# Per-batch down products against joint down products of two batches, in a conditioned mix with adapters

## The chip, the cores and the metric

The kernel runs on one core of one Trainium2 chip. The metric is the time on the device in microseconds; of several executions the median counts. The engines are TensorE (PE, matrix products; PEld its weight loads), VectorE (DVE), ScalarE (ACT), GpSimd (POOL) and SyncE (SP, which here issues all DMAs).

## What is computed

There are 64 batches of x, each 128 channels by 2048 positions in float32. Every batch has a mixing matrix of 128 x 128, chosen among 16 by its condition, and an adapter of rank 16, chosen among 8.

```python
# x (64,128,2048); condition (64,), adapter_ids (64,); W (16,128,128); A (8,2048,16); B (8,16,2048)
x = x + einsum('bct,bcd->bdt', x, W[condition])
Bx = einsum('bni,bri->bnr', x, B[adapter_ids])        # ALPHA / RANK = 1
out = einsum('bnr,bor->bno', Bx, A[adapter_ids])
return x + out
```

## The kernel before

The identity is added to the chosen matrix, so that the mixed batch y comes from one product. It is made transposed, positions on the partitions: 16 chunks of 128 positions, each the product of an x chunk (as the weights) with w_sel (128 columns), float32. Four chunks are a group and fill one PSUM bank of 512 columns (`mix`, L288 to L300); the trace has two records for every float32 product, so a group is 8 records. ScalarE copies each bank to y_sb (`keep`, L417 to L423). Three banks take turns; the last group of a body of four batches has bank 1 by the line `bank_of[-1] = 1`.

The down product (`down`, L302) contracts the positions with b_sel, 16 columns of weights for each of 16 chunks. Four chunks at a time run in four column strips of the array, by `tile_position=(0, Q * t)`, and leave four partial sums in part_cols. VectorE copies them to SBUF (`keep_part`, L493). `total` (L315) adds the strips and spreads the 16 values over 128 partitions by one float32 product with spread. `split_v` (L497 to L509) cuts the result into three bf16 terms, laid out on the partitions, with four VectorE operations, each waiting for the one before. Then the up product (`up`, L325, bf16, 16 chunks of 128 columns, four banks of up_ps) needs a_sel, a copy of the adapter's stacked A terms that VectorE makes (`pick_a`, L514), and the up_ps banks free, that is `z_done` of the batch before. `finish` (L518) adds y_sb and up_ps into z, over 2048 columns, and SyncE stores z. The last two batches are finished bank by bank (L574 to L580).

The order is written out by hand on each engine. TensorE's loop has 15 bodies of four batches after four batches written out; in a step of batch b it mixes group 0, does the down of b - 1, the up of b - 2, group 1, the total of b - 1, and groups 2 and 3 (`step`, L356). VectorE's step does the finish of b, the split of b + 1, a pick and the part copy of b + 2. GpSimd selects w and b for each batch into two buffers each (`select_w`, `select_b`); w waits until the mixing two batches earlier is done, b until the down two batches earlier is. SyncE alternates one load of x (which waits for the mixing of the batch whose slot it takes, four slots) and one store (which waits for `z_done`). In the beginning A is split and turned on TensorE (`turn`), and the turned tiles are copied by VectorE and ScalarE (`stack`).

```python
        part_cols, v_cols = v_ps[:, 0:D], v_ps[:, D:2 * D]
```

Of the kernel before, what the change touches and what calls it, by code (L numbers as in the profile page):

```python
# [33 lines left out]
BF16 = mybir.dt.bfloat16  # L34
# [6 lines left out]
def cond_mix_adapter_kernel(nc, x, condition, adapter, mix_w, up_a, down_b, out):  # L41
# [13 lines left out]
    BODIES = N // SLOTS  # L55
    LEAD = SLOTS + 2
# [24 lines left out]
    with ExitStack() as ctx:  # L81
# [28 lines left out]
        part_sb = sb("part_sb", [P, D])  # L110
        v_first = sb("v_first", [P, D], BF16)
        v_rest = sb("v_rest", [P, D])
        v_second = sb("v_second", [P, D], BF16)
        v_terms = [sb(f"v_terms{s}", [P, D], BF16) for s in range(2)]
# [5 lines left out]
        part_cols, v_cols = v_ps[:, 0:D], v_ps[:, D:2 * D]  # L120
# [29 lines left out]
        a_ready_act = sem("a_ready_act")  # L150
# [74 lines left out]
        def _(pool):  # L225
# [47 lines left out]
            select_b(0, 0)  # L273
            select_b(1, 1)
            for b in range(2, SLOTS):
                first_w(b)
                select_b(b, b % 2)
            pool.wait_ge(w_loaded, 16)
            with pool.Fori(1, BODIES) as i:
                for k in range(SLOTS):  # L280
                    select_w(i * SLOTS + k, k % 2)
                    select_b(i * SLOTS + k, k % 2)
# [4 lines left out]
        def _(pe):  # L287
# [14 lines left out]
            def down(b, k):  # L302
# [3 lines left out]
                wait(pe, v_step, 3 * b - 1)  # L306
                for q in range(CHUNKS // TILES):
                    for t in range(TILES):
                        c = q * TILES + t
                        last = nc.tensor.matmul(part_cols[Q * t:Q * t + R, :], b_sel[k % 2][:, c * R:(c + 1) * R],  # L310
                                                y_sb[k][:, c * D:(c + 1) * D], start=(q == 0),
                                                stop=(q == CHUNKS // TILES - 1), tile_position=(0, Q * t))
                last.then_inc(part_made, 1)

            def total(b):  # L315

                pe.wait_ge(part_kept, b + 1)
# [3 lines left out]
            def up_chunk(k, c):  # L321
                return nc.tensor.matmul(up_ps[:, c * D:(c + 1) * D], a_sel[k % 2][:, c * P:(c + 1) * P],  # L322
                                        v_terms[k % 2][:, :], start=True, stop=True)

            def up(b, k, picks=None):  # L325
                pe.wait_ge(v_split, b + 1)
                pe.wait_ge(a_ready, b if picks is None else picks)
                wait(pe, z_done, b)
                for c in range(CHUNKS):
                    last = up_chunk(k, c)  # L330
                last.then_inc(up_made, 1)

# [63 lines left out]
            up(0, 0, 1)
            down(2, 2)
            mix(3, 3, 2)
            mix(3, 3, 3)
            total(2)  # L400
            pe.wait_ge(a_ready_act, 1)
            up(1, 1, 1)
# [13 lines left out]
        def _(act):  # L416
# [18 lines left out]
            act.wait_ge(adapter_loaded, 16)  # L435
            adapter_1 = act.value_load(adapter_sb[0:1, 1:2], min_val=0, max_val=ADAPTERS - 1)
# [34 lines left out]
            act.wait_ge(part_made, N)  # L471
# [3 lines left out]
        def _(dve):  # L475
# [17 lines left out]
            def keep_part(b):  # L493
                dve.wait_ge(part_made, b + 1)
                nc.vector.tensor_copy(part_sb[:, :], part_cols).then_inc(part_kept, 1)  # L495

            def split_v(b, s):  # L497
# [10 lines left out]
                nc.vector.scalar_tensor_tensor(out=v_terms[s][:, :], in0=v_second[:, :], scalar=minus_v2[:, 0:1],  # L508
# [28 lines left out]
            adapters = [adapter_of(b) for b in range(SLOTS)]  # L537
# [9 lines left out]
            split_v(0, 0)  # L547
# [8 lines left out]
            keep_part(2)
            pick_a(adapters[2], 0)
            split_v(2, 0)
            finish(1, 1, 0)
            pick_a(adapters[3], 1)  # L560
            keep_part(3)
            for b in range(2, SLOTS):
                step(b, b, 0)
            with dve.Fori(1, BODIES - 1) as i:
                for k in range(SLOTS):
                    step(i * SLOTS + k, k, i * 16)
            step(N - 4, 0, 16 * (BODIES - 1))
# [42 lines left out]
```

## Time and profile before

| what | value |
|---|---|
| three timed runs | 404.6, 407.81 and 408.7 us, median 407.81 |
| profiled execution | span 404.4 us, 14375 instructions; no time of its own apart from the span is given |
| TensorE busy | 386.0 us, weight loads 363.3 |
| VectorE, ScalarE, GpSimd busy | 300.0, 163.2 and 63.3 us |
| clock of TensorE | granted in full, mean 0.996 |
| DMA | 137.64 MB, mean 341 GB/s |

The profile is one execution. Times in it are us from its first instruction. A row of the timeline gives start, duration, engine, line, operation, tile written <- tiles read, shapes, the count of records merged in the row, and in brackets how long the engine stood idle before and who released it. Durations of matmuls are modelled and overlap, so lengths of phases are read from one phase's start to the next's.

### The profile page before, as it was taken

To read this page: it belongs to the slowest core of one execution; us is meant where nothing else is said; L and a number is where in the kernel's file an instruction comes from. 1 tells how busy PE (TensorE), PEld (TensorE's weight loads), DVE (VectorE), ACT (ScalarE), POOL (GpSimd) and SP (SyncE) were. 2 spreads that over 40 slices of the span, in tenths; PEclk is the share of its full clock that TensorE was granted. 3 is DMA by queue.
4 is the path that set the end of the run, shared out by engine and by line. 5 is a ranking of instruction groups with operands and counts; after the bars stand their busy time and mean duration, and the time that the engine had idled before them with its cause. 6 is when DMAs were issued, how large, how long until landed. Compare 5 with 4: busy or idle time off the path is not lost.

```text
span 404.4 us, 14375 instructions
## 1 busy us (share of the span) xinstructions
PE 386.0 (95%) x5376; PEld 363.3 (90%) x5376; DVE 300.0 (74%) x478; ACT 163.2 (40%) x269; POOL 63.3 (16%) x150
## 2 busy tenths in 40 slices
PE   3899989999999999999999999999999999999992
PEld 3798889999999999999999999999999999999982
DVE  0977777787778777877786777778777877777785
ACT  1675333344334334433443343344334433443440
POOL 1711111111111111111111111111111111111100
PEclk9999999999999999999999999999999999999998
DMA  6984899999999999999999999999999999999837
GB/s 213 421 335 178 307 310 293 370 363 357 370 361 350 340 387 353 348 372 360 361 369 349 355 360 351 362 357 370 378 356 333 350 369 370 359 331 390 356 156 260
DMA packets 20607, 137.77 MB, mean 341 GB/s; under 512 B 2292, under 2 KB 2804, under 8 KB 4340
## 3 DMA queue, kind: packets, MB, share of 16 engines
q1 hardware_dynamic: 20596, 137.64, 94.3%
q8 instruction: 6, 0.10, 0.1%
q14 instruction: 5, 0.04, 0.0%
HBM read 70.52 MB, written 67.11 MB: 340 GB/s over the span
## 4 chain that ended last, share of the span: by engine, by line
PE 89%; DVE 3%; POOL 2%; DMA 2%; issue 1%; SPq 1%; ACT 0%; DVEq 0%; POOLq 0%
PE y_ps L297 55%; PE v_ps L310 15%; PE up_ps L322 15%; PE v_ps L318 4%; DMA w_first<-in_mix_w 1%; POOL spread L266 1%; DVE a_terms L521 1%; PE up_ps L351 1%; DVE a_terms L579 1%; ACT a_stack L433 0%; DVE a_sel L516 0%; DMA cond_sb<-in_condition 0%; SPq L176 0%; DVE v_rest L502 0%; POOLq L233 0%
## 5 line engine op out<-in xcount | busy, mean ns | idle before, releaser
L297 PE MATMUL y_ps<-w_sel,x_sb 128*128 128x128 f32 x2048 | 256.2, 279 | 6.4 <-POOL w_sel L241 6.3
L297 PEld LDWEIGHTS y_ps<-w_sel,x_sb 128*128 128x128 f32 x2048 | 241.6, 194 | 7.2 <-issue 7.0
L422 ACT COPY y_sb<-y_ps 128x512 f32<-128x512 f32 x256 | 150.3, 587 | 222.8 <-PE y_ps L297 222.7
L521 DVE TENSOR_TENSOR a_terms<-y_sb,up_ps 128x2048 f32<-128x2048 f32 x62 | 141.9, 2289 | 50.1 <-PE up_ps L322 50.1
L322 PEld LDWEIGHTS up_ps<-v_terms,a_sel 128*128 128x128 bf16 x1024 | 57.5, 98 | 16.3 <-issue 13.6
L322 PE MATMUL up_ps<-v_terms,a_sel 128*128 128x128 bf16 x1024 | 68.3, 220 | 3.2 <-DVE v_terms L508 2.3
L310 PE MATMUL v_ps<-y_sb,b_sel 128*16 128x128 f32 x2048 | 68.5, 274 | 1.4 <-issue 1.2
L229 POOL TENSOR_TENSOR w_sel<-w_all,ident 128x128 f32<-128x128 f32 x60 | 27.5, 458 | 208.1 <-PE y_ps L297 207.8
L310 PEld LDWEIGHTS v_ps<-y_sb,b_sel 128*16 128x16 f32 x2048 | 50.3, 96 | 9.4 <-issue 1.8
L516 DVE COPY a_sel<-a_stack 128x2048 bf16 x63 | 43.0, 683 | 0.6 <-ACT a_stack L433 0.6
L235 POOL COPY b_sel<-b_all 128x256 f32 x64 | 26.8, 419 | 102.1 <-PE v_ps L310 101.1
L495 DVE COPY part_sb<-v_ps 128x128 f32<-128x128 f32 x63 | 18.4, 291 | 29.6 <-PE v_ps L310 29.4
L508 DVE SCALAR_TENSOR_TENSOR v_terms<-v_second,minus_v,v_rest 128x128 bf16<-128x128 bf16 x64 | 27.2, 425 | 2.3
L318 PE MATMUL v_ps<-part_sb,spread 128*128 128x128 f32 x128 | 25.0, 277 | 0.5 <-ACT part_sb L472 0.4
L502 DVE SCALAR_TENSOR_TENSOR v_rest<-v_first,minus_v,v_ps 128x128 f32<-128x128 bf16 x64 | 22.2, 348 | 2.3
L318 PEld LDWEIGHTS v_ps<-part_sb,spread 128*128 128x128 f32 x128 | 19.4, 192 | 1.0 <-ACT part_sb L472 0.7
L505 DVE CAST v_second<-v_rest 128x128 bf16<-128x128 f32 x64 | 17.2, 269 | 2.2
L500 DVE CAST v_first<-v_ps 128x128 bf16<-128x128 f32 x64 | 18.2, 284 | 0.7 <-PE v_ps L318 0.6
L351 PE MATMUL up_ps<-ident_bf,a_terms 128*128 128x128 bf16 x128 | 7.8, 219 | 1.3 <-POOL spread L266 1.3
L351 PEld LDWEIGHTS up_ps<-ident_bf,a_terms 128*128 128x128 bf16 x128 | 7.4, 98 | 1.5 <-POOL spread L266 1.5
L433 ACT COPY a_stack<-up_ps 128x1024 bf16<-128x1024 bf16 x8 | 7.7, 1016 | 1.8 <-PE up_ps L351 1.8
L480 DVE CAST a_terms<-a_all 128x1024 bf16<-128x1024 f32 x2 | 1.5, 762 | 8.7 <-DMA a_all<-in_up_a 8.7
(29 smaller groups left out, 36.7 us busy)
## 6 DMA issues: line engine op xcount, KB each, us to landing
x_sb<-in_x SPq DMA_DIRECT2D x63, 1024.0 KB, 8.3
out_z<-a_terms SPq DMA_DIRECT2D x62, 1024.0 KB, 10.1
out_z<-a_terms SPq DMA_DIRECT2D x8, 256.0 KB, 3.0
a_all<-in_up_a SPq DMA_DIRECT2D x2, 512.0 KB, 7.0
b_all<-in_down_b SPq DMA_DIRECT2D x1, 1024.0 KB, 10.2
w_all<-in_mix_w SPq DMA_DIRECT2D x1, 1024.0 KB, 14.8
x_sb<-in_x SPq DMA_DIRECT2D x1, 768.0 KB, 4.2
w_first<-in_mix_w SPq DMA_DIRECT2D x4, 64.0 KB, 7.2
```

Source lines behind the costliest of these rows:

```text
L229: nc.gpsimd.tensor_tensor(w_sel[s][:, :], w_all[:, bass.ds(which * D, D)], ident[:, :], ALU.add).then_inc(w_ready, 1)
L235: nc.gpsimd.tensor_copy(b_sel[s][:, :], b_all[:, bass.ds(which * (CHUNKS * R), CHUNKS * R)]).then_inc(b_ready, 1)
L297: last = nc.tensor.matmul(y_ps[bank_of[n]][:, j * D:(j + 1) * D], x_sb[k][:, c * P:(c + 1) * P], w_sel[k % 2][:, :], start=True, stop=True)
L310: last = nc.tensor.matmul(part_cols[Q * t:Q * t + R, :], b_sel[k % 2][:, c * R:(c + 1) * R], y_sb[k][:, c * D:(c + 1) * D], start=(q == 0) ...
L318: nc.tensor.matmul(v_cols, spread[:, :, :].rearrange("p j r -> p (j r)"), part_sb[:, :], start=True, stop=True).then_inc(v_made, 1)
L322: return nc.tensor.matmul(up_ps[:, c * D:(c + 1) * D], a_sel[k % 2][:, c * P:(c + 1) * P], v_terms[k % 2][:, :], start=True, stop=True)
L351: last = nc.tensor.transpose(stack_ps[a % 2][:, c * P:(c + 1) * P], a_terms[:, a * CHUNKS + c, :, :].rearrange("p j r -> p (j r)"), ident_ ...
L422: nc.scalar.copy(y_sb[k][:, g * BANK:(g + 1) * BANK], y_ps[bank_of[k * GROUPS + g]][:, :]).then_inc(y_kept, 1)
L502: nc.vector.scalar_tensor_tensor(out=v_rest[:, :], in0=v_first[:, :], scalar=minus_v1[:, 0:1], in1=v_cols, op0=ALU.mult, op1=ALU.add).then ...
L508: nc.vector.scalar_tensor_tensor(out=v_terms[s][:, :], in0=v_second[:, :], scalar=minus_v2[:, 0:1], in1=v_rest[:, :], op0=ALU.mult, op1=AL ...
L516: nc.vector.tensor_copy(a_sel[s][:, :], a_flat[:, bass.ds(which * T, T)]).then_inc(a_ready, 1)
L521: nc.vector.tensor_tensor(z_sb[k], y_sb[k][:, :], up_ps[:, :], ALU.add).then_inc(z_done, 1)
```

## The change

Two batches form a pair. The two downs follow each other and write the two halves of part_cols, now 256 columns; one part copy, one total of 256 columns and one split serve both. v_terms has one buffer of 256 columns in place of two of 128. The two ups follow in the next pair's mixing: the first after that pair's fifth group, the second after its eighth. In VectorE's step the first finish stands at the beginning and the second at the end. ScalarE no longer makes the pick of batch 1. At the start the first pair's downs are done together after group 0 of batch 2, and at the end the last pair's two downs, total, split, ups and finishes all follow the loop.

```diff
-        part_cols, v_cols = v_ps[:, 0:D], v_ps[:, D:2 * D]
+        part_cols, v_cols = v_ps[:, 0:2 * D], v_ps[:, 2 * D:4 * D]
...
-            def select_b(b, s):
+            def select_b(b, s, pair):
                 which = pool.value_load(adapter_sb[0:1, bass.ds(b, 1)], min_val=0, max_val=ADAPTERS - 1)
-                wait(pool, part_made, b - 1)
+                wait(pool, part_made, pair)
...
-            def down(b, k):
+            def down(b, k, p, side):
                 pe.wait_ge(y_kept, GROUPS * (b + 1))
                 pe.wait_ge(b_ready, b + 1)
-                wait(pe, v_step, 3 * b - 1)
+                if side == 0:
+                    wait(pe, v_step, 3 * p - 1)
+                cols = slice(side * D, (side + 1) * D)
...
-                last.then_inc(part_made, 1)
+                if side == 1:
+                    last.then_inc(part_made, 1)
...
-            def step(b, k, landed):
+            def step(b, k, p, landed):
                 mix(b, k, 0, landed)
-                down(b - 1, (k - 1) % SLOTS)
-                up(b - 2, (k - 2) % SLOTS)
+                down(b - 2, (k - 2) % SLOTS, p - 1, 0)
+                down(b - 1, (k - 1) % SLOTS, p - 1, 1)
                 mix(b, k, 1)
-                total(b - 1)
+                total(p - 1)
                 mix(b, k, 2)
                 mix(b, k, 3)
+                mix(b + 1, k + 1, 0, landed)
+                up(b - 2, 0, p - 1)
+                for g in range(1, GROUPS):
+                    mix(b + 1, k + 1, g)
+                up(b - 1, 1, p - 1)
...
-            def step(b, k, stored):
-                which = adapter_of(b + 2)
-                finish(b, k, stored)
-                split_v(b + 1, (k + 1) % 2)
-                pick_a(which, k % 2)
-                keep_part(b + 2)
+            def step(b, k, p, before, now):
+                which = [adapter_of(b - 2), adapter_of(b - 1)]
+                finish(b - 3, (k - 3) % SLOTS, before)
+                keep_part(p - 1)
+                pick_a(which[0], 0)
+                split_v(p - 1)
+                pick_a(which[1], 1)
+                finish(b - 2, (k - 2) % SLOTS, now)
...
-            up_by_bank(N - 2, SLOTS - 2)
-            down(N - 1, SLOTS - 1)
-            total(N - 1)
-            up_by_bank(N - 1, SLOTS - 1)
+            down(N - 2, SLOTS - 2, PAIRS - 1, 0)
+            down(N - 1, SLOTS - 1, PAIRS - 1, 1)
+            total(PAIRS - 1)
+            up_by_bank(N - 2, 0, PAIRS - 1)
+            up_by_bank(N - 1, 1, PAIRS - 1)
```

TensorE, the first batch of a loop body before: mixing (y_ps, with the bank's number), down and total (v_ps) and up (up_ps).

```order
L297 MATMUL y_ps0<-w_sel0,x_sb0 128x128 x4
L79 ISA
L310 MATMUL v_ps<-y_sb3,b_sel1 16x128 x16
L327 REGISTER_ALU
L322 MATMUL up_ps<-v_terms0,a_sel0 128x128 x16
L297 MATMUL y_ps1<-w_sel0,x_sb0 128x128 x4
L318 MATMUL v_ps<-part_sb,spread 128x128
L79 REGISTER_ALU
L297 MATMUL y_ps2<-w_sel0,x_sb0 128x128 x4
L79 REGISTER_ALU
L297 MATMUL y_ps0<-w_sel0,x_sb0 128x128 x4
```

The same place after the change begins with both downs:

```order
L297 MATMUL y_ps0<-w_sel0,x_sb0 128x128 x4
L304 ISA
L80 ISA
L312 MATMUL v_ps<-y_sb2,b_sel0 16x128 x16
L312 MATMUL v_ps<-y_sb3,b_sel1 16x128 x16
L297 MATMUL y_ps1<-w_sel0,x_sb0 128x128 x4
L321 MATMUL v_ps<-part_sb,spread 128x256
L80 REGISTER_ALU
L297 MATMUL y_ps2<-w_sel0,x_sb0 128x128 x4
```

and goes on with the second group of three, in which the first up stands, to the second up:

```order
L297 MATMUL y_ps0<-w_sel0,x_sb0 128x128 x4
L292 REGISTER_ALU
L80 ISA
L297 MATMUL y_ps1<-w_sel1,x_sb1 128x128 x4
L80 REGISTER_ALU
L325 MATMUL up_ps<-v_terms,a_sel0 128x128 x16
L80 REGISTER_ALU
L297 MATMUL y_ps2<-w_sel1,x_sb1 128x128 x4
L297 MATMUL y_ps0<-w_sel1,x_sb1 128x128 x4
L80 REGISTER_ALU
L297 MATMUL y_ps1<-w_sel1,x_sb1 128x128 x4
L325 MATMUL up_ps<-v_terms,a_sel1 128x128 x16
```

The downs have moved together, the up has moved from behind the down to behind the first group of the second batch, and the other up behind its last.

TensorE, the last batch of a body before; y_ps1 is written, then the total, y_ps2 and y_ps1 again:

```order
L310 MATMUL v_ps<-y_sb2,b_sel0 16x128 x16
L322 MATMUL up_ps<-v_terms1,a_sel1 128x128 x16
L79 REGISTER_ALU
L297 MATMUL y_ps1<-w_sel1,x_sb3 128x128 x4
L318 MATMUL v_ps<-part_sb,spread 128x128
L297 MATMUL y_ps2<-w_sel1,x_sb3 128x128 x4
L79 REGISTER_ALU
L297 MATMUL y_ps1<-w_sel1,x_sb3 128x128 x4
```

After the change:

```order
L297 MATMUL y_ps0<-w_sel1,x_sb3 128x128 x4
L325 MATMUL up_ps<-v_terms,a_sel0 128x128 x16
L80 REGISTER_ALU
L297 MATMUL y_ps1<-w_sel1,x_sb3 128x128 x4
L297 MATMUL y_ps2<-w_sel1,x_sb3 128x128 x4
L80 REGISTER_ALU
L297 MATMUL y_ps1<-w_sel1,x_sb3 128x128 x4
L325 MATMUL up_ps<-v_terms,a_sel1 128x128 x16
```

Between the two groups that write y_ps1 only the group of y_ps2 is left.

VectorE at the end of the program, before; y_sb2 and y_sb3 are batches 62 and 63, v_terms their splits, a_sel1 the last pick:

```order
L500 CAST v_first<-v_ps 128x128
L502 SCALAR_TENSOR_TENSOR v_rest<-v_first,minus_v1,v_ps 128x128
L505 CAST v_second<-v_rest 128x128
L508 SCALAR_TENSOR_TENSOR v_terms0<-v_second,minus_v2,v_rest 128x128
L516 ISA
L516 COPY a_sel1<-a_stack 128x2048
L579 TENSOR_TENSOR a_terms<-y_sb2,up_ps 128x512 x4
L500 CAST v_first<-v_ps 128x128
L502 SCALAR_TENSOR_TENSOR v_rest<-v_first,minus_v1,v_ps 128x128
L505 CAST v_second<-v_rest 128x128
L508 SCALAR_TENSOR_TENSOR v_terms1<-v_second,minus_v2,v_rest 128x128
L579 TENSOR_TENSOR a_terms<-y_sb3,up_ps 128x512 x4
```

After the change:

```order
L517 TENSOR_TENSOR a_terms<-y_sb1,up_ps 128x2048
L512 ISA
L512 COPY a_sel0<-a_stack 128x2048
L512 ISA
L512 COPY a_sel1<-a_stack 128x2048
L496 CAST v_first<-v_ps 128x256
L498 SCALAR_TENSOR_TENSOR v_rest<-v_first,minus_v1,v_ps 128x256
L501 CAST v_second<-v_rest 128x256
L504 SCALAR_TENSOR_TENSOR v_terms<-v_second,minus_v2,v_rest 128x256
L568 TENSOR_TENSOR a_terms<-y_sb2,up_ps 128x512 x4
L568 TENSOR_TENSOR a_terms<-y_sb3,up_ps 128x512 x4
```

There is one split, behind both picks, and the eight bank additions of the last two batches follow it.

## Rows read from the trace of the kernel before

**Rows 1.** The page, part 1: busy us, share of the span, instructions

```profile
PE 386.0 (95%) x5376; PEld 363.3 (90%) x5376; DVE 300.0 (74%) x478; ACT 163.2 (40%) x269; POOL 63.3 (16%) x150
```

**Rows 2.** Timeline of one batch in the loop, TensorE (down, ups, mixing, total, mixing)

```profile
200.47 1.07 PE L310 MATMUL v_ps<-y_sb,b_sel 128*16 128x128 f32 x32
...
201.03 0.51 PE L310 MATMUL v_ps<-y_sb,b_sel 128*16 128x128 f32 x12
...
201.47 1.07 PE L322 MATMUL up_ps<-v_terms,a_sel 128*128 128x128 bf16 x16
...
202.38 1.11 PE L297 MATMUL y_ps<-w_sel,x_sb 128*128 128x128 f32 x8
...
203.32 0.39 PE L318 MATMUL v_ps<-part_sb,spread 128*128 128x128 f32 x2
...
203.55 2.84 PE L297 MATMUL y_ps<-w_sel,x_sb 128*128 128x128 f32 x24
...
206.32 1.07 PE L310 MATMUL v_ps<-y_sb,b_sel 128*16 128x128 f32 x32
```

**Rows 3.** Timeline of the same batch, VectorE and ScalarE: part copy, finish, bank copy

```profile
201.61 0.29 DVE L495 COPY part_sb<-v_ps 128x128 f32<-128x128 f32 x1 [0.25 <-PE v_ps L310]
...
202.65 2.29 DVE L521 TENSOR_TENSOR a_terms<-y_sb,up_ps 128x2048 f32<-128x2048 f32 x1 [0.75 <-PE up_ps L322]
...
203.52 0.59 ACT L422 COPY y_sb<-y_ps 128x512 f32<-128x512 f32 x1 [2.35 <-PE y_ps L297]
```

**Rows 4.** Timeline of the start, to the first body of the loop

```profile
21.20 2.05 PE L297 MATMUL y_ps<-w_sel,x_sb 128*128 128x128 f32 x16
...
28.78 1.95 PE L351 MATMUL up_ps<-ident_bf,a_terms 128*128 128x128 bf16 x32
...
29.87 1.93 ACT L433 COPY a_stack<-up_ps 128x1024 bf16<-128x1024 bf16 x2 [0.31 <-PE up_ps L351]
...
32.02 0.69 DVE L516 COPY a_sel<-a_stack 128x2048 bf16 x1 [0.56 <-ACT a_stack L433]
...
36.17 2.05 PE L297 MATMUL y_ps<-w_sel,x_sb 128*128 128x128 f32 x16
...
38.06 0.39 PE L318 MATMUL v_ps<-part_sb,spread 128*128 128x128 f32 x2
...
38.29 1.06 PE L322 MATMUL up_ps<-v_terms,a_sel 128*128 128x128 bf16 x16
...
39.18 1.11 PE L297 MATMUL y_ps<-w_sel,x_sb 128*128 128x128 f32 x8
...
39.73 2.28 DVE L521 TENSOR_TENSOR a_terms<-y_sb,up_ps 128x2048 f32<-128x2048 f32 x1
...
42.15 1.05 PE L322 MATMUL up_ps<-v_terms,a_sel 128*128 128x128 bf16 x16 [0.87 <-DVE a_terms L521]
...
54.89 0.49 PE L310 MATMUL v_ps<-y_sb,b_sel 128*16 128x128 f32 x9 [1.21 <-issue]
```

**Rows 5.** Timeline of the end: last mixing, last down, split, up, finish

```profile
390.64 1.95 PE L297 MATMUL y_ps<-w_sel,x_sb 128*128 128x128 f32 x16
...
394.52 1.07 PE L310 MATMUL v_ps<-y_sb,b_sel 128*16 128x128 f32 x32
...
396.49 0.29 DVE L500 CAST v_first<-v_ps 128x128 bf16<-128x128 f32 x1
...
397.88 1.07 PE L322 MATMUL up_ps<-v_terms,a_sel 128*128 128x128 bf16 x16 [1.42 <-DVE v_terms L508]
...
398.38 2.48 DVE L579 TENSOR_TENSOR a_terms<-y_sb,up_ps 128x512 f32<-128x512 f32 x4 [0.56 <-PE up_ps L322]
```

**Rows 6.** DMA: page's GB/s by slice, loads to landing, one window (engines' busy, PEclk, share, GB/s)

```profile
GB/s 213 421 335 178 307 310 293 370 363 357 370 361 350 340 387 353 348 372 360 361 369 349 355 360 351 362 357 370 378 356 333 350 369 370 359 331 390 356 156 260
...
x_sb<-in_x SPq DMA_DIRECT2D x63, 1024.0 KB, 8.3
...
200.00:250.00 50.00, 50.00 (x717) 47.01 (x717) 37.54 (x62) 19.65 (x34) 7.51 (x18) 1.00 1.00 360
```

More of the change, by code:

```diff
@@ L55, in cond_mix_adapter_kernel @@
     BODIES = N // SLOTS
+    PAIRS = N // 2
     LEAD = SLOTS + 2
@@ L109, in cond_mix_adapter_kernel @@
         minus_v2 = sb("minus_v2", [P, 1])
[L110 to L114, printed above, removed]
+        part_sb = sb("part_sb", [P, 2 * D])
+        v_first = sb("v_first", [P, 2 * D], BF16)
+        v_rest = sb("v_rest", [P, 2 * D])
+        v_second = sb("v_second", [P, 2 * D], BF16)
+        v_terms = sb("v_terms", [P, 2 * D], BF16)
         y_ps = [ctx.enter_context(nc.psum_tensor(f"y_ps{i}", [P, BANK], F32)) for i in range(Y_BANKS)]
@@ L338, in up_by_bank @@
                     for c in range(4 * g, 4 * g + 4):
-                        last = up_chunk(k, c)
+                        last = up_chunk(side, c)
                     last.then_inc(up_made, 1)
@@ L377, in _ @@
             turn(1)
-            down(0, 0)
             mix(2, 2, 0, 16)
+            down(0, 0, 0, 0)
+            down(1, 1, 0, 1)
             mix(2, 2, 1)
@@ L389, in _ @@
             turn(7)
-            down(1, 1)
             mix(3, 3, 0, 16)
-            total(1)
-            mix(3, 3, 1)
             pe.wait_ge(stacked_dve, ADAPTERS)
             pe.wait_ge(stacked_act, ADAPTERS)
[L396 to L402, printed above, removed]
-            with pe.Fori(1, BODIES) as i:
-                for k in range(SLOTS):
-                    step(i * SLOTS + k, k, i * 16 + 16)
-            up_by_bank(N - 2, SLOTS - 2)
-            down(N - 1, SLOTS - 1)
-            total(N - 1)
-            up_by_bank(N - 1, SLOTS - 1)
+            up(0, 0, 0)
+            for g in range(1, GROUPS):
+                mix(3, 3, g)
+            up(1, 1, 0)
+            with pe.Fori(1, BODIES) as i:
+                for half in range(2):
+                    step(i * SLOTS + 2 * half, 2 * half, i * 2 + half, i * 16 + 16)
+            down(N - 2, SLOTS - 2, PAIRS - 1, 0)
[3 more added lines that the diff above has]
+            up_by_bank(N - 1, 1, PAIRS - 1)
         groups_of = {term: [j for j in range(TERMS) if A_TERM[j] == term] for term in (1, 2, 3)}
@@ L506, in split_v @@
                 dve.wait_ge(v_step, 3 * b + 3)
-                nc.vector.scalar_tensor_tensor(out=v_terms[s][:, :], in0=v_second[:, :], scalar=minus_v2[:, 0:1],
+                nc.vector.scalar_tensor_tensor(out=v_terms[:, :], in0=v_second[:, :], scalar=minus_v2[:, 0:1],
                                                in1=v_rest[:, :], op0=ALU.mult, op1=ALU.add).then_inc(v_split, 1)
@@ L546, in _ @@
             stack(3)
[L547 removed]
+            split_v(0)
             for a in range(4, ADAPTERS):
@@ L552, in _ @@
             pick_a(adapters[0], 0)
-            keep_part(1)
-            split_v(1, 1)
+            pick_a(adapters[1], 1)
             finish(0, 0, 0)
[L556 to L567, printed above, removed]
-            last = adapter_of(N - 1)
+            step(SLOTS, 0, 2, 0, 0)
+            step(SLOTS + 2, 2, 3, 0, 16)
+            with dve.Fori(2, BODIES) as i:
+                step(i * SLOTS, 0, i * 2, i * 16 - 16, i * 16 - 16)
+                step(i * SLOTS + 2, 2, i * 2 + 1, i * 16 - 16, i * 16)
+            last = [adapter_of(b) for b in range(WHOLE, N)]
             finish(N - 3, 1, 16 * (BODIES - 1))
-            split_v(N - 2, 0)
-            pick_a(last, 1)
+            pick_a(last[0], 0)
+            pick_a(last[1], 1)
+            split_v(PAIRS - 1)
             for b in range(WHOLE, N):
-                if b == N - 1:
-                    split_v(b, 1)
                 dve.wait_ge(z_stored[b % SLOTS], 16 * (BODIES - 1))
```

50 lines of the change are left out of this document (22 added, 28 removed).

## The prediction

> **What bounds the kernel now.** I began with the page's busy line: TensorE works 386.0 of 404.4 us [rows 1]. A busy TensorE can still hide waits, so next came the timeline of one batch in the middle of the loop [rows 2]: a down phase starts at 200.47, the ups at 201.47, one mix group at 202.38, the total at 203.32, three mix groups at 203.55, the next down at 206.32. That is 5.85 us a batch, and nothing stands idle for another engine. So inside the loop time falls only if TensorE's own sequence gets shorter. The same rows price the pieces. 24 mix records take 2.84 us and 2 records of the total 0.39, so a record costs (2.84 - 0.39)/22, about 0.112, and a group of 8 records 0.895. Three groups would be 2.685, but the down comes 2.77 after they begin: entering a down costs 0.09. The group after the ups takes 0.94, so leaving the bf16 ups costs 0.05. In a down, 20 of 32 records start in 201.03 - 200.47 = 0.56 us: rounds of four at 0.11, eight rounds 0.88, and the phase takes 1.00, so leaving it costs 0.12. Where mixing follows a down directly, 16 records take 38.06 - 36.17 = 1.89 instead of 1.79 [rows 4]: 0.10.
> Then I read the other engines for their lateness [rows 3], then start and end. At the start TensorE enters its loop at 39.18, waits 0.87 for a finish at 42.15 and has a hole of 1.21 at 54.89 that no engine releases [rows 4]. The loop's last mixing ends at 390.64 + 1.79 = 392.43 [rows 5]; 392.43 - 39.18 = 353.25 against 60 x 5.85 = 351.0, so holes cost about 2.3: the finish 0.9, the rest 1.4. From 392.43 to the end are 11.9 us in which TensorE mostly waits for VectorE's splits and finishes.
> The span is 404.4; no separate time of that execution is given, but the lowest of the three timed runs is 404.6, their median 407.8. I make the sum on the span and carry its difference to the median. A run here can be told from no change at about 1%, 4.1 us.
>
> **The loop, per pair.** The arithmetic stays: 64 mix records, 32 downs, 32 ups, and totals over 256 columns in all. What changes is how often TensorE turns from one kind to another. Before: 2 x 5.85 = 11.70. After, in the new order: a mix group after an up and before a down 0.895 + 0.05 + 0.09 = 1.035; two downs without a seam 1.00 + 0.88 = 1.88; a group after a down 0.995; the total at twice the width 0.23 + 0.21 = 0.44 (its stream doubles, only the small fixed part of two records goes); three groups 2.685; the up 38.29 to 39.18, 0.89 [rows 4]; three groups after it 2.735; the second up 0.89. Sum 11.55, so 0.15 less a pair, 4.5 us over 30 pairs. Bounds of the joined down: at the very best the seam saves the whole 0.21 of entry and exit and mixing after a down costs no more than after an up, 6 us in all; at the worst a seam with fresh waits costs as much as an entry and the gain is 1.8 us. I take 4.5, since every phase of the sum has its own row.
>
> **New waits in the loop.** (a) The last group of a four-batch body writes bank 1, which was used two groups earlier. Before, the total stood between; now the two groups are adjacent bar one. ScalarE's copy starts 203.52 for the group that started at 202.38 and takes 0.59 [rows 3], so the bank is free 1.73 after that group started, with hand-off about 1.85; the new user wants it 0.94 + 0.895 = 1.84 after. Nothing to 0.2 us for a broken weight prefetch; I take 0.1, over 15 bodies 1.5 us. Cost range 0 to 3.
> (b) The second up waits for the finish of the first batch. A finish starts 202.65 - 201.47 = 1.18 after its up and takes 2.29 [rows 3]; the up that waited for one at 42.15 followed its end (39.73 + 2.28 = 42.01) by 0.14 [rows 4]. That is 3.61; TensorE arrives after 0.89 + 2.735 = 3.63. Met with 0.02 to spare: cost 0, at worst 0.1 a pair, 3 us. Behind this up stand the next pair's mixing and everything after.
> (c) The total waits for one copy of 256 columns. A column costs VectorE (2.29 - 0.29)/1920 = 1.04 ns, so 128 more cost 0.13. The downs start 1.035 into the pair; the copy starts 201.61 - 200.47 = 1.14 plus 0.88 later, at 3.06, lasts 0.42 and ends at 3.48; TensorE arrives at 3.91. The finish of the batch before, which stands ahead of the copy, runs from 0.29 to 2.58, also in time.
> (d) The split of the pair: four operations and hand-off take 397.88 - 396.49 = 1.39 [rows 5], with 4 x 0.13 now at most 1.92. It begins 0.65 after the total, 4.56, and ends by 6.5; the first up is due at 7.04. Half a microsecond to spare. The first pick goes between the part copy and the split; the second, 0.69, behind the split, ends about 7.2, before the finish at 8.2. On GpSimd, the selections of w are now queued behind a selection of b that waits for both downs, at 3.1; mixing of the second batch, which needs one of them, starts at 6.1, 3 us later. On SyncE a load waits as ever for mixing and a store for the finish; they come as load 6.1, store 10.5, load 10.6, store 14.1. A load lands after 8.3 [rows 6] and has three batches, 17 us, before its mixing. All this costs nothing.
>
> **The start.** Mixing of batch 2 begins at 21.20, held by its weights from GpSimd [rows 4]; before, a down filled the time ahead. From there: group 1.00 and entry 0.09, two downs 1.88, group 1.00 (25.17), two turns 1.79, total 0.49, group 0.90, two turns 1.79, group 0.95 (31.09), then the last turns. Before, these began at 28.78 and ScalarE's stack copies ended at 29.87 + 1.93 = 31.80, 3.02 later; now 34.11. The pick follows by 0.22 and takes 0.69, and the up starts at 35.15. Up 0.89, three groups 2.74 and the bank wait 0.1, up 0.89: the loop begins at 39.8, 0.6 later. The 0.9 wait for the finish at 42.15 goes, since the first finish is out of the way. The 1.4 of other holes I keep.
> Loop end: 39.8 + 30 x 11.55 + 1.5 + 1.4 = 389.2, which is 3.2 before the 392.4 of now.
>
> **The end.** Here the change takes it back. Call the loop's end E. Before, batch 62 was split, up-projected and its finish (four banks) ran beside the down and total of batch 63. Now both downs are still to come, and both finishes follow one split. VectorE: the finish of batch 61 to E + 2.58, two picks to E + 4.0. The total is ready sooner: 0.09 + 1.97 (394.52 to 396.49) + 0.88 + 0.13 + 0.13 = E + 3.2, so the picks hold the split by 0.8. Split 1.79 to 1.92, up at E + 5.9; first bank 398.38 - 397.88 = 0.50 later, four banks 2.48 [rows 5], to E + 8.85; the up of 63 waits for all four and comes at E + 9.0; 0.50 and 2.48 again, E + 11.95; and from there the last store as before, 404.35 - 400.86 = 3.5. In all 15.5 against 11.9: 3.6 us lost. Bounds: 2.8 if the picks hide, 4.1 if TensorE, idle for most of this stretch, falls from 2.4 to 1.2 GHz and brings each first bank a quarter of an up (0.22) later. I take 3.5.
> Sum: 389.2 + 15.5 = 404.7, 0.3 more than 404.4. **On the median: 407.8 + 0.3 = 408.1.**
>
> **Rivals.**
> Transfers hold the pace. The 16 DMA engines show share 1.00 at 360 GB/s through the loop [rows 6], so they may be unable to go faster than 5.85 a batch. Then the loop's net 3 us are lost and the result is 407.7 span, 411.0 on the median. Against it: slices of this same run reach 421 GB/s, and a load may land up to 17 us after issue where it needs 8.3, so a queue growing by 0.05 us a batch would not reach TensorE in 60 batches. 15%.
> The Trainium skill (DMA: Bandwidth & Descriptors, Bandwidth) says that between HBM and SBUF about 358 GB/s binds a core. The measured 360 would fit that, the 421 of a slice does not; by the rule the loop would stay at 5.85 and the time would be that of this rival.
> Slower: the split is late. One place: the first up of each pair waits for four VectorE operations in a row, each now 256 columns wide. It decides once they take over 2.45 instead of 1.9. If operations twice as wide took twice as long, 2.78, each pair would lose 0.35, 30 pairs 10.5: 418.6. For it: GpSimd's copies run beside them; against it: the fixed part of a 128-column copy (0.29, of which columns are 0.13) isn't doubled. 13%.
> Faster: the loop loses nothing. The seam saves 0.21, the bank wait is met in time and the unexplained hole of 1.4 is gone: 404.7 - 1.8 - 1.5 - 1.4 = 400.0, 403.4 on the median. For it: no row shows the bank wait, and the hole has no releaser. Against it: three things at once. 17%.
>
> **How the numbers follow.** Forecast 55%. Its own spread (start, hole and tail about 1 us each, the bank wait 1.5) leaves nearly all of it within 1%, 3% beyond on the fast and 2% on the slow side. The transfers' case lies near the edge, a third of its 15% beyond. Faster by over 1%: 12 of the faster case's 17, plus 3, 15%. Slower: 13 + 5 + 2, 20%. Within 1%: 65%. The range 403.5 to 412.5 takes in the transfers' case and the faster one, and leaves out the late split.
>
> **What would show it.** Right: 11.55 us between the starts of joined downs every pair; a down phase of 1.88; loop end near 389; the first up of the tail almost 6 us behind it, 8 finish banks in two groups and 15.5 us in all. A PE idle before the last mix group of each body, released by ScalarE, is (a). Wrong: idle time before the ups with VectorE as releaser, mixing that waits for x, a period at 11.7, or an end no longer than 12 us.

## The result, and the profile after

The changed kernel takes 403.48 us in the median of 15 runs (402.73 to 404.11), the kernel before in as many runs 405.77 (404.51 to 410.03). The ratio is 0.9934, interval 0.991 to 0.9958: 0.7% faster, 2.3 us between the medians and 2.7 by the ratio. The forecast was 0.3 us slower, 408.1 in a range of 403.5 to 412.5. Of the 4.6 us between 408.1 and 403.5, 2.0 lie in the start of the count (407.8 was the median of three runs, more runs give 405.8), the rest in the sum. The profiled execution took 403.31 with a span of 401.6, so 1.7 us lie around the span; span against span it is 401.6 after 404.4.

The page's busy line, GB/s by slice, and two DMA groups (KB each, us to landing) of the changed kernel:

```profile
PE 383.1 (95%) x5312; PEld 368.7 (92%) x5312; DVE 271.4 (68%) x319; ACT 161.2 (40%) x268; POOL 69.8 (17%) x150
...
GB/s 229 405 337 157 344 355 354 362 378 359 374 357 364 366 348 375 359 369 366 352 374 356 362 357 370 371 361 373 351 365 353 367 350 382 352 370 348 233 194 225
...
x_sb<-in_x SPq DMA_DIRECT2D x63, 1024.0 KB, 8.6
...
out_z<-a_terms SPq DMA_DIRECT2D x62, 1024.0 KB, 6.2
```

TensorE's share is what it was [rows 1]. Loads land as before (8.6, [rows 6] had 8.3), stores in 6.2 us, though a pair now takes 0.14 us less (11.56 after 11.70). In the window from 200 to 250 us the DMA engines are busy for 0.96 of the time at 361 GB/s, where before it was 1.00 at 360 [rows 6]. The transfers weren't what held the pace.

One pair, TensorE's timeline of the changed kernel (start, duration, engine, line, operation, records); it answers to [rows 2]:

```profile
202.04 1.94 PE L312 MATMUL v_ps<-y_sb,b_sel 128*16 128x128 f32 x64
...
203.91 1.16 PE L297 MATMUL y_ps<-w_sel,x_sb 128*128 128x128 f32 x8
...
204.91 0.60 PE L321 MATMUL v_ps<-part_sb,spread 128*128 128x256 f32 x2
...
205.34 2.84 PE L297 MATMUL y_ps<-w_sel,x_sb 128*128 128x128 f32 x24
...
208.02 1.06 PE L325 MATMUL up_ps<-v_terms,a_sel 128*128 128x128 bf16 x16
...
208.91 2.90 PE L297 MATMUL y_ps<-w_sel,x_sb 128*128 128x128 f32 x24
...
211.65 1.06 PE L325 MATMUL up_ps<-v_terms,a_sel 128*128 128x128 bf16 x16
...
212.54 1.11 PE L297 MATMUL y_ps<-w_sel,x_sb 128*128 128x128 f32 x8
...
213.58 1.94 PE L312 MATMUL v_ps<-y_sb,b_sel 128*16 128x128 f32 x64
```

Read from start to start: two downs 1.87, the group after them 1.00, the total 0.43, three groups 2.68, the up 0.89, three groups 2.74, the up 0.89, the group before the next downs 1.04. Together 11.54 us. Every term of the forecast's sum is met within 0.01.

VectorE in the same pair: part copy, last operation of the split, finish of the first batch, as in [rows 3]:

```profile
204.05 0.42 DVE L491 COPY part_sb<-v_ps 128x256 f32<-128x256 f32 x1 [0.49 <-PE v_ps L312]
...
206.85 0.48 DVE L504 SCALAR_TENSOR_TENSOR v_terms<-v_second,minus_v,v_rest 128x256 bf16<-128x256 bf16 x1
...
209.18 2.29 DVE L517 TENSOR_TENSOR a_terms<-y_sb,up_ps 128x2048 f32<-128x2048 f32 x1 [1.24 <-PE up_ps L325]
```

The part copy ends at 204.47, 0.44 before the total. The split ends at 207.33, 0.69 before its up at 208.02. The finish ends at 211.47 and the second up starts at 211.65, 0.18 later; the hand-off takes 0.14, so the fit is as close as it was said to be, and nothing waits.

The chain that ended last, with the starts of joined downs, shows the period:

```profile
190.53 1.87 PE v_ps L312 x64
...
202.11 1.87 PE v_ps L312 x64
...
213.65 1.87 PE v_ps L312 x64
...
375.49 1.87 PE v_ps L312 x64
```

Pairs alternate between 11.58 and 11.54. From the loop's start to its end it is 11.56 a pair.

Start (first group of batch 2, first up, first group of the loop) and end (last up of the loop, last downs, split, the two ups and their finishes), to be held against [rows 4] and [rows 5]:

```profile
20.66 1.16 PE L297 MATMUL y_ps<-w_sel,x_sb 128*128 128x128 f32 x8 [0.85 <-POOL w_sel L241]
...
34.60 1.05 PE L325 MATMUL up_ps<-v_terms,a_sel 128*128 128x128 bf16 x16 [1.19 <-DVE a_sel L512]
...
39.16 1.11 PE L297 MATMUL y_ps<-w_sel,x_sb 128*128 128x128 f32 x8
```

```profile
385.07 1.06 PE L325 MATMUL up_ps<-v_terms,a_sel 128*128 128x128 bf16 x16
...
386.06 1.94 PE L312 MATMUL v_ps<-y_sb,b_sel 128*16 128x128 f32 x64
...
389.64 0.42 DVE L496 CAST v_first<-v_ps 128x256 bf16<-128x256 f32 x1
...
391.48 1.89 PE L325 MATMUL up_ps<-v_terms,a_sel 128*128 128x128 bf16 x16 [2.29 <-DVE v_terms L504]
...
392.19 2.48 DVE L568 TENSOR_TENSOR a_terms<-y_sb,up_ps 128x512 f32<-128x512 f32 x4 [0.77 <-PE up_ps L325]
...
394.82 1.87 PE L325 MATMUL up_ps<-v_terms,a_sel 128*128 128x128 bf16 x16 [1.45 <-DVE a_terms L568]
...
395.51 2.48 DVE L568 TENSOR_TENSOR a_terms<-y_sb,up_ps 128x512 f32<-128x512 f32 x4 [0.84 <-PE up_ps L325]
```

The loop begins at 39.16 and would go on with mixing at 385.07 + 0.89 = 385.96. From there to the end are 15.6 us.

### The profile page after: what moved, and what is told of

Read it like the earlier page. It is cut to its first block, busy times and chain, and to the rows that moved or that the text cites. A ratio compares the mean times of both kernels' runs of the same rounds, so it can differ in the third digit from the quotient of the medians.

```text
span 401.6 us, 14000 instructions
## 1 busy us (share of the span) xinstructions
PE 383.1 (95%) x5312; PEld 368.7 (92%) x5312; DVE 271.4 (68%) x319; ACT 161.2 (40%) x268; POOL 69.8 (17%) x150
## 4 chain that ended last, share of the span: by engine, by line
PE 91%; DVE 2%; POOL 2%; DMA 1%; issue 1%; SPq 1%; ACT 0%; POOLq 0%; DVEq 0%
PE y_ps L297 58%; PE v_ps L312 14%; PE up_ps L325 14%; PE v_ps L321 3%; POOL spread L266 1%; DMA w_first<-in_mix_w 1%; PE up_ps L354 1%; DVE a_terms L568 1%; DVE a_sel L512 0%; ACT a_stack L435 0%; POOL w_sel L241 0%; POOLq L233 0%; DMA cond_sb<-in_condition 0%; SPq L176 0%; DVEq L82 0%
## 5 line engine op out<-in xcount | busy, mean ns | idle before, releaser
L325 PEld LDWEIGHTS up_ps<-v_terms,a_sel 128*128 128x128 bf16 x1024 | 63.3, 99 | 6.3 <-issue 3.0
L312 PE MATMUL v_ps<-y_sb,b_sel 128*16 128x128 f32 x2048 | 62.1, 273 | 0.0
L229 POOL TENSOR_TENSOR w_sel<-w_all,ident 128x128 f32<-128x128 f32 x60 | 34.8, 580 | 58.4 <-PE y_ps L297 47.6
L491 DVE COPY part_sb<-v_ps 128x256 f32<-128x256 f32 x31 | 13.2, 425 | 16.5 <-PE v_ps L312 16.5
L496 DVE CAST v_first<-v_ps 128x256 bf16<-128x256 f32 x32 | 13.6, 424 | 12.5 <-PE v_ps L321 12.5
L321 PE MATMUL v_ps<-part_sb,spread 128*128 128x256 f32 x64 | 19.3, 383 | 0.5 <-ACT part_sb L468 0.5
L504 DVE SCALAR_TENSOR_TENSOR v_terms<-v_second,minus_v,v_rest 128x256 bf16<-128x256 bf16 x32 | 15.5, 485 | 1.1
L498 DVE SCALAR_TENSOR_TENSOR v_rest<-v_first,minus_v,v_ps 128x256 f32<-128x256 bf16 x32 | 15.4, 481 | 1.1
L321 PEld LDWEIGHTS v_ps<-part_sb,spread 128*128 128x128 f32 x64 | 9.7, 192 | 0.8 <-ACT part_sb L468 0.8
L501 DVE CAST v_second<-v_rest 128x256 bf16<-128x256 f32 x32 | 9.4, 294 | 1.1
```

Of the source, the lines that this page charges most:

```text
L229: nc.gpsimd.tensor_tensor(w_sel[s][:, :], w_all[:, bass.ds(which * D, D)], ident[:, :], ALU.add).then_inc(w_ready, 1)
L312: last = nc.tensor.matmul(part_cols[Q * t:Q * t + R, cols], b_sel[side][:, c * R:(c + 1) * R], y_sb[k][:, c * D:(c + 1) * D], start=(q == ...
L321: nc.tensor.matmul(v_cols, spread[:, :, :].rearrange("p j r -> p (j r)"), part_sb[:, :], start=True, stop=True).then_inc(v_made, 1)
L325: return nc.tensor.matmul(up_ps[:, c * D:(c + 1) * D], a_sel[side][:, c * P:(c + 1) * P], v_terms[:, side * D:(side + 1) * D], start=True, ...
L498: nc.vector.scalar_tensor_tensor(out=v_rest[:, :], in0=v_first[:, :], scalar=minus_v1[:, 0:1], in1=v_cols, op0=ALU.mult, op1=ALU.add).then ...
L504: nc.vector.scalar_tensor_tensor(out=v_terms[:, :], in0=v_second[:, :], scalar=minus_v2[:, 0:1], in1=v_rest[:, :], op0=ALU.mult, op1=ALU.a ...
```

## Experiments

The forecast was wrong in a sum whose loop terms were right, so the runs were aimed at what differed: the hole of 1.2 us in TensorE (a gap that no engine releases) [rows 4] that isn't in the changed kernel, the seam on which the gain was said to rest, the bank wait, the width of the total, and the end. Ratios are against the kernel before on the same chip. Spans are of the profiled executions.

**The kernel before again, twice (e1, e10).** No edit.

> The kernel before, unchanged, to see whether its hole of 1.2 us in TensorE (none releases it, right behind a 16 KB packet of the instruction queue) is there in another execution. Theory A (TensorE runs out of instructions: the fetch of a block comes late by where the block's border lies in its stream): the hole is there again, near 53 us, 1 to 2 us long, and span near 404. Rival B (an accident of one execution, or a transfer's jitter): no hole, or one elsewhere, and the span 1.2 us shorter. Ratio 1.00 either way.

> The kernel before once more, for a third look at its hole. A (TensorE waits for a block of instructions): the hole is again behind the same instruction, the 1216th record or so, and TensorE goes on 1.3 us after the instruction queue's packet has ended. B: elsewhere or absent.

e1: 405.53 us (10 runs, 404.06 to 408.86), ratio 1.0017 (0.9989 to 1.0045), span 403.9. e10: one run, 405.77, span 404.0. TensorE in the down of batch 5 in both, and the next down of e1:

```profile
52.22 0.84 PE L310 MATMUL v_ps<-y_sb,b_sel 128*16 128x128 f32 x23
...
53.99 0.49 PE L310 MATMUL v_ps<-y_sb,b_sel 128*16 128x128 f32 x9 [0.94 <-issue]
...
59.73 1.07 PE L310 MATMUL v_ps<-y_sb,b_sel 128*16 128x128 f32 x32 [0.40 <-DVE v_rest L502]
```

```profile
52.73 0.84 PE L310 MATMUL v_ps<-y_sb,b_sel 128*16 128x128 f32 x23
...
54.50 0.49 PE L310 MATMUL v_ps<-y_sb,b_sel 128*16 128x128 f32 x9 [0.94 <-issue]
```

The instruction queue's row in a window of e10 from 52.2 to 52.3 us (packets, MB, share):

```profile
q8 instruction: 1, 0.02, 61.2%
```

23 records, then a gap, in every one of three executions at the same record of the stream: 1.2 us as in [rows 4], and 0.9. Each time a 16 KB packet of the instruction queue has just ended: it runs from 52.44 to 53.54 in the first profile, 51.78 to 52.71 in e1 and 52.22 to 53.20 in e10, and the last record that TensorE starts before the gap is at 53.40, 52.79 and 53.30. TensorE goes on at 54.89, 53.99 and 54.50, always 1.3 us behind the packet's end, though 1.5, 1.2 and 1.2 behind its own last record. From this down's start to the next one's takes 7.32, 7.51 and 7.20 us where it is 5.85 nearly all through the loop, so that the gap and what follows it cost 1.35 to 1.66; in e1 0.4 of it is a wait of the next down, at 59.73, for VectorE's split. That TensorE waits there for its instructions is read from these times; no row names it, and the queue's rows don't say whose packet it is. A packet alone brings no gap: each profile has five more. Rival B, an accident of one execution, has fallen.

**Shifts of the stream (e2, e12 on the kernel before; e3, e11 on the changed one).**

```diff
             pe.wait_ge(built, 4)
+            for _ in range(COUNT):      # 64 (e2, e11), 30 (e12), 34 (e3)
+                nc.tensor.matmul(up_ps[0:R, 0:1], ident_bf[:, 0:R], ident_bf[:, 0:1], start=True, stop=True)
```

> The kernel before with 64 one-column products (128 instructions) added on TensorE where it idles for its first weights, so that every later instruction lies 128 places further in its stream. A: the hole of 1.2 us at 53 moves to another place in the first body or vanishes; if it vanishes the time falls by about 1.3 us, ratio 0.997. B (a semaphore, or DMA traffic at that time): it stays in the fifth down at the same place and length. Either: the products themselves end before 6.3 us and cost nothing; the granted clock may rise earlier, which would take up to 1 us off the start.

> The kernel before with 30 idle-time products (60 instructions). A: the hole is gone or at another record, as with 128 instructions. B: it stays where it was, shifted by 60 records, and only the larger shift removed it by chance.

> The changed kernel with 34 one-column products (68 instructions, what its start lost against before: 32 products of a down with their weight loads and a total) in the same idle time. A: the instructions of its loop lie again where those of before lay against the blocks, and a hole of 1 to 1.5 us comes back in the first body, ratio 0.997 against 0.9934 without it. B: no hole, ratio 0.993.

> The changed kernel with 64 idle-time products (128 instructions) at the start. A (position against the blocks decides): some shift must bring a hole into the changed kernel; 68 instructions did not, 128 may: a hole of 1 to 1.5 us in the first body, span 402.9. B (the changed loop is free of it at any shift, for instance since its body is shorter): none, span 401.6.

On the kernel before both shifts take the gap out of its place. e12 (span 403.1) in the down of batch 5, and in the ups behind the next down:

```profile
52.86 1.07 PE L310 MATMUL v_ps<-y_sb,b_sel 128*16 128x128 f32 x32
...
53.86 1.07 PE L322 MATMUL up_ps<-v_terms,a_sel 128*128 128x128 bf16 x16
...
59.70 1.37 PE L322 MATMUL up_ps<-v_terms,a_sel 128*128 128x128 bf16 x16
```

All 32 records are there and the ups follow 1.00 after. But the ups at 59.70 take 1.37 where others take 1.07: within them TensorE starts nothing from 59.83 to 60.17, and 60.17 is again 1.31 behind the end of an instruction packet (57.94 to 58.86). Counted over all of TensorE's records from record 0, weight loads, waits and register instructions included, the gap stands ahead of record 1217 in all three profiles of the kernel before and ahead of record 1473 in e12, 256 further. So in e12 (one run) the gap didn't go. It moved 256 records on and shrank to 0.3 us: the place in the stream decides, not the instruction. In e2 no gap is left: TensorE comes to these two records 3.6 and 3.7 us after a packet's end. The added products run in idle time, so they may also bring the packets forward; how much of the effect is the place and how much the earlier packet, the two runs don't part.

The timed runs don't confirm what that is worth. e2 was expected at 0.997 and came at 1.0000 (404.71 us, 0.9981 to 1.0019, which leaves 0.997 out; span 402.1, the shortest of its ten runs), against 1.0017 of e1. In the profiles it can be seen, if one counts from the start of batch 2 to the end of the span, since GpSimd brings batch 2 in earlier or later from run to run: 383.2, 383.3 and 382.9 us with the gap (first profile, e1, e10), 381.9 and 381.8 with the shift (e12, e2), 380.9 in the changed kernel. So of some 2.2 us between the kernels 1.0 to 1.5 go with the gap and 0.9 to 1.0 with the new order.

The changed kernel showed no gap with 68 instructions (403.34 us, ratio 0.9967, 0.9948 to 0.9987; span 401.5), against the expectation, and none with 128 (one run, 403.35, span 401.6). Its time is that of the unshifted changed kernel, 403.48; the ratio is nearer to 1 because the kernel before ran at 404.91 on that chip. TensorE comes to the same two places of its stream, records 1217 and 1473, 2.5 us or more behind the packets' ends in all three (53.30 against 50.78, and 63.77 against 59.38, without a shift), so if the places are the same there, the instructions have long arrived. Why the packets come later against the work in the kernel before stays open.

**The seam of the downs (e4).**

```diff
-                mix(b, k, 0, landed)
                 down(b - 2, (k - 2) % SLOTS, p - 1, 0)
+                mix(b, k, 0, landed)
                 down(b - 1, (k - 1) % SLOTS, p - 1, 1)
```

> The changed kernel with the two downs of a pair parted by the first mix group (down, mix, down, mix, total). Computation and waits of the other engines unchanged. A (the gain in the loop is the seam of the downs): each pair now enters and leaves a down twice and mixes after a down twice, 3.18 against 2.92 us, 0.26 more, over 30 pairs 7.8 us: 411 us, ratio 1.012. B (the gain comes from fewer totals and splits, the seam is free): ratio 0.993 to 0.995.

411.12 us, ratio 1.0158 (1.0136 to 1.0181), span 409.2. The pair's beginning in TensorE:

```profile
204.68 1.07 PE L312 MATMUL v_ps<-y_sb,b_sel 128*16 128x128 f32 x32
...
205.67 1.16 PE L297 MATMUL y_ps<-w_sel,x_sb 128*128 128x128 f32 x8
...
206.76 1.07 PE L312 MATMUL v_ps<-y_sb,b_sel 128*16 128x128 f32 x32
...
207.76 1.16 PE L297 MATMUL y_ps<-w_sel,x_sb 128*128 128x128 f32 x8
...
208.75 0.60 PE L321 MATMUL v_ps<-part_sb,spread 128*128 128x256 f32 x2
```

From the first down to the total 4.07 us, where the joined order has 2.87 plus a group of 1.04 ahead, 3.91; with the entry after the up, which began at 203.69 and took 0.89 (204.68 - 203.69 - 0.89 = 0.10), it is 4.17, 0.26 more a pair. Over 30 pairs that is 7.8 us, and the spans differ by 7.6 (409.2 and 401.6). The computation, the one total and the one split are the same. So the loop's gain is the seam: joined totals and splits without it would lose.

**The width of the total (e7).**

```diff
-                nc.tensor.matmul(v_cols, spread..., part_sb[:, :], start=True, stop=True).then_inc(v_made, 1)
+                for side in range(2):
+                    cols = slice(side * D, (side + 1) * D)
+                    last = nc.tensor.matmul(v_cols[:, cols], spread..., part_sb[:, cols], start=True, stop=True)
+                last.then_inc(v_made, 1)
```

> The changed kernel with the pair's total made as two products of 128 columns in place of one of 256. A (a total's time is its stream; width saves only the small fixed part of two records): 0.02 us more a pair, period 11.56 to 11.60, span 402.2. B (a product has a fixed cost of its own near 0.1 us): 0.2 us more a pair, 6 us in all.

One run, 407.14 us, span 405.4, ratio 1.003 against the median of before. The period is 11.56 and 11.60, 0.02 more a pair, as A has it; a wide total saves next to nothing. Most of the rest, 3.5 us, lies ahead of the loop, in instructions that the edit doesn't touch: see the section on the hardware.

**The banks (e6).**

```diff
-    bank_of = [n % Y_BANKS for n in range(SLOTS * GROUPS)]
-    bank_of[-1] = 1
+    bank_of = [0, 1, 0, 2, 1, 0, 2, 1, 0, 2, 0, 1, 2, 0, 1, 2]
```

> The changed kernel with another table of banks: 0 1 0 2 1 0 2 1 0 2 0 1 2 0 1 2. A bank is used again after two groups only where two downs or a total stand between. A (the last group of each body waits for ScalarE's copy): the bodies take twice 11.54 us where they took 11.54 + 11.58, 0.6 us less over 15 bodies, ratio 0.992 to 0.993, which only the trace can tell from the changed kernel. B (the 0.04 comes from the loop's branch): the period stays at 11.54 and 11.58.

402.65 us, ratio 0.9932 (0.9909 to 0.9955), span 401.2. Starts of joined downs in the chain:

```profile
190.82 1.87 PE v_ps L311 x64
...
202.36 1.87 PE v_ps L311 x64
...
213.90 1.87 PE v_ps L311 x64
```

11.54 every time, through all 30 pairs and with the loop's branch still in it. The 0.04 of each body was the wait for the bank. The span fell by 0.4 and not by 0.6, since this run began its loop at 39.74, 0.6 later, and had a shorter end.

**The end (e5), end and banks (e8).** What changes in e5:

```diff
-                pe.wait_ge(a_ready, b + 1)
-                pe.wait_ge(z_done, banks_before(b))
+                pe.wait_ge(a_ready_act, b - WHOLE + 1)
                 for g in range(GROUPS):
+                    pe.wait_ge(z_done, WHOLE if b == WHOLE else WHOLE + g + 1)
...
+            act.wait_ge(up_made, N - 3)
+            nc.scalar.copy(a_sel[0][:, :], a_flat[:, bass.ds(last_a[0] * T, T)]).then_inc(a_ready_act, 1)
             act.wait_ge(part_made, PAIRS)
             nc.scalar.copy(part_sb[:, :], part_cols).then_inc(part_kept, 1)
+            act.wait_ge(up_made, N - 2)
+            nc.scalar.copy(a_sel[1][:, :], a_flat[:, bass.ds(last_a[1] * T, T)]).then_inc(a_ready_act, 1)
...
-            pick_a(last[0], 0)
-            pick_a(last[1], 1)
```

> The changed kernel with another end: ScalarE makes the last two picks beside VectorE, and each bank of the last up waits for the same bank of the finish before, not for all four. A (the end is a chain through VectorE: finish, two picks, split, up, four banks, up, four banks): the picks held the split by about 0.8 us, and the gap between the two groups of banks is 0.8; the end shrinks from 15.6 to 14.0 us, span 400.0, ratio 0.990. B (the end is set by the stores and their queue, so that a shorter chain doesn't shorten it): span 401.6 as without it, ratio 0.994.

> Both the new end and the new table of banks on the changed kernel, as a version that should beat both: 401.6 - 1.6 - 0.6 = 399.4 us span, ratio 0.988. If the two don't add up (the end's wait only moves to the stores), span 400 to 401.6.

e5: 402.78 us, ratio 0.9938 (0.9909 to 0.9967), span 400.6. e8: 401.63 us (6 runs), ratio 0.9918 (0.9886 to 0.9951), span 399.9. The end of e5, last downs, split and the eight banks:

```profile
386.01 1.94 PE L313 MATMUL v_ps<-y_sb,b_sel 128*16 128x128 f32 x64
...
389.18 0.42 DVE L504 CAST v_first<-v_ps 128x256 bf16<-128x256 f32 x1 [0.70 <-PE v_ps L322]
...
391.52 4.87 DVE L573 TENSOR_TENSOR a_terms<-y_sb,up_ps 128x512 f32<-128x512 f32 x8 [0.56 <-PE up_ps L326]
```

The split starts 3.17 after the downs where it was 389.64 - 386.06 = 3.58, so the picks had held it 0.4, not 0.8. The last bank is done at 396.39 instead of 397.99: the chain is 1.6 shorter, 0.4 by the picks, 0.8 by the pause between the two groups of banks, and 0.2 because the first bank came 0.5 and not 0.7 after its up, at full clock, which isn't the edit's doing (e4, e6 and e7 have it too). But the span falls by only 1.0, since from the last bank to the end it is 4.2 instead of 3.6: the eight banks come without a pause, and their stores land 3.6 us after issue instead of 3.0. B has a part, 0.6 of 1.6. The timed runs don't part e5 from the changed kernel (0.9938 and 0.9934). End and banks add up to what each had brought in its profile: 401.6 - 1.0 - 0.4 = 400.2, and e8 has 399.9; 399.4 was expected.

**The start (e9), on top of e8.**

```diff
-            first_w(0)
-            first_w(1)
             nc.gpsimd.memset(spread[:, :, :], 0.0).then_inc(filled, 1)
...
             for n in range(TERMS):
+                if n == TERMS // 2:
+                    first_w(0)
...
+            first_w(1)
+            first_w(2)
...
             select_b(0, 0, 0)
             select_b(1, 1, 0)
-            for b in range(2, SLOTS):
-                first_w(b)
-                select_b(b, b % 2, b // 2)
+            select_b(2, 0, 1)
+            first_w(3)
+            select_b(3, 1, 1)
```

> The changed kernel with the new end and the new banks, and with another start: GpSimd builds the spread matrix in the stretches in which it waits for the first weights, and adds the identity to the weights of batch 2 before the b selections. A (TensorE stands idle from 16.4 to 17.9 and again before batch 2 for GpSimd alone): turns begin near 16.5, batch 2 near 19 (its x lands near there), the loop 1.2 to 2 us earlier, and TensorE has no idle stretch of over 2 us in which its clock could fall, so the times scatter less: span 398.2, ratio 0.985 to 0.988. B (VectorE's stacking or x sets the start): no more than 0.3 us against the kernel with end and banks alone.

400.12 us (4 runs, 399.74 to 400.52), ratio 0.986 (0.984 to 0.9881), span 398.7. First turns, batch 2 and the loop's first group:

```profile
16.07 1.95 PE L356 MATMUL up_ps<-ident_bf,a_terms 128*128 128x128 bf16 x32
...
19.34 1.13 PE L299 MATMUL y_ps<-w_sel,x_sb 128*128 128x128 f32 x8 [1.32 <-issue]
...
37.76 1.11 PE L299 MATMUL y_ps<-w_sel,x_sb 128*128 128x128 f32 x8
```

Turns begin at 16.07 instead of 17.86, batch 2 at 19.34 instead of 20.66, the loop at 37.76, 1.4 before the changed kernel's 39.16. Before batch 2 TensorE still waits 1.3 us for something no row names. This version is the fastest of the study, 1.4% below the kernel before; its interval lies wholly below that of the changed kernel.

## Why the prediction was wrong

**What bounds the kernel** was right: TensorE's own order sets the loop.

**The loop's arithmetic** was right, phase by phase, and e4 and e7 show that the reason was, too: fewer changes between kinds of product pay, the total's width doesn't.

**The step that failed** is the one sentence "The 1.4 of other holes I keep": 1.4 us forecast, 0 measured. The hole had no releaser, I knew no cause, and I carried it over as if it belonged to the order of the work. As far as the runs show, it goes by the place in TensorE's stream and by how early an instruction packet has ended before it. Three profiles of the kernel before have it, of two shifted copies one has 0.3 of it 256 records further and one none, and none of the changed kernel's has it. With 0 in its place the sum is 403.3, 1.1 faster than before instead of 0.3 slower. It is 1.4 of the 3.1 by which the sum missed. The rest is the bank wait (0.9, which would have turned the sign too, by less), the start (0.6) and rounding of the loop (0.3). I had written its disappearance into the faster rival, as one of three conditions.

**The bank wait (a)** was right in kind and too large: 0.1 a body forecast, 0.04 measured (e6), 1.5 against 0.6 us. **The start**: the loop was to begin 0.6 later and began level. From batch 2 to the loop the forecast was 39.8 - 21.2 = 18.6 us, and it took 18.5, where the kernel before takes 18.0 in all its profiles: that step was right. But batch 2 began at 20.66 and not at 21.20. It isn't the edit: batch 2 begins at 21.20, 20.59 and 21.10 in the first profile, e1 and e10, and at 20.66, 20.58 and 20.50 in the changed kernel, e3 and e11, when GpSimd has its weights ready, and e6 has 21.28. The forecast counted from a late execution; that the changed kernel's was an earlier one is luck.

**Waits (b), (c), (d)** cost nothing, as said. **The end** was forecast at 15.5 us and took 15.6. Within it the picks weighed 0.4 rather than 0.8, which was made up by TensorE's clock: it fell to half at 391.26, just before the ups, and their first banks came 0.7 after their start and not 0.5. That was in the bounds, not in the sum.

| term, us | forecast | changed kernel |
|---|---|---|
| loop begins | 39.8 | 39.16 |
| 30 pairs of 11.55 | 346.5 | 30 x 11.54 = 346.2 |
| bank waits | 1.5 | 0.6 |
| holes | 1.4 | 0 |
| end | 15.5 | 15.6 |
| span | 404.7 | 401.6 |

0.64 + 0.3 + 0.9 + 1.4 - 0.1 is 3.1, the whole difference.

**The range** was said to take in the faster rival. It didn't: that rival's 403.4 lies below the lower bound of 403.5, and so, by a hair, does the result.

**The rivals.** Transfers holding the pace: fallen, the pair takes 11.56, and 11.54 in e8; the limit of about 358 GB/s that the Trainium skill gives (DMA: Bandwidth & Descriptors, Bandwidth) doesn't bind here, since 4.19 MB in 11.56 us are 363 GB/s, with a slice of 382. The late split: fallen, 0.69 to spare. The loop loses nothing: this one came nearest; of its three conditions the hole went and the bank wait nearly went, the seam's gain stayed at the forecast's.

## What to carry to other kernels

A gap in the critical engine that nothing releases isn't a constant of the program: see whether an instruction packet ends shortly ahead of it, and put both "stays" and "goes" into the sum, since an edit ahead of it moves the stream; the gap can come back smaller, one block on. When narrow products in column strips alternate with full ones, count the changes of kind and not the products: parting the two downs by a single group costs 0.26 us a pair, more than the whole change gains there. And a step that is batched in the loop must be paid at the end, where nothing covers it: here 3.7 us of the 6.5 that were saved up to the loop's end (1.4 of them the hole), of which another order got back 1.0 in its profile.

## What the runs showed of the hardware

The clock can fall because one small engine is late; one run shows it. In e7 GpSimd's chain of spread selections came late, so TensorE stood idle for 3.1 us ahead of the turns:

```profile
19.69 3.60 PE L357 MATMUL up_ps<-ident_bf,a_terms 128*128 128x128 bf16 x32 [3.09 <-POOL spread L266]
```

Its windows of 14 to 18, 18 to 22 and 22 to 25 us (busy of PE, PEld, DVE, ACT, POOL, then the granted clock, DMA share, GB/s):

```profile
14.00:18.00 4.00, 2.60 (x24) 2.41 (x22) 3.90 (x6) 3.08 (x5) 3.17 (x6) 1.00 1.02 418
...
18.00:22.00 4.00, 2.31 (x22) 2.31 (x23) 2.89 (x6) 0.55 (x2) 2.59 (x5) 0.58 1.02 424
...
22.00:25.00 3.00, 3.00 (x21) 2.80 (x18) 1.07 (x2) 1.64 (x2) 0.09 (x1) 0.50 1.02 418
```

The granted clock was 1.0 until 18.6 us, 2.0 us into that idle time, and then 0.5, that is 1.2 of 2.4 GHz, until 25.4. The turns took 3.6 us for 1.96, and the loop's first downs began at 43.7 instead of 40.2; 1.8 of this is the later start, the other 1.6 came with the half clock. The other profiles were idle there for 0.3 to 1.9 us, or not at all, and kept the full clock there. Whether the kernel before's scattered times (403.3 to 410.0 us) come from such starts or from longer instruction gaps wasn't seen, since no profile fell on one of them.

What looks like a late block of instructions leaves TensorE idle for 0.9 to 1.2 us here, 0.3 in e12, and in all four cases it resumes 1.3 us after a packet of the instruction queue has ended.
